# Normalised rows of a transformer block written by ScalarE instead of VectorE

**Trace summary.** One profiled execution on the slowest core, in us unless ns is written; L12 is line 12 of the kernel. 1 busy time (PEld: TensorE's weight loads), 2 busy tenths in 40 slices (PEclk: granted clock), 3 DMA queues, 4 the chain that ended last, 5 costly groups with the idle time before them and its releaser, 6 DMA issues.

```text
span 972.8 us, 15462 instructions
## 1 busy us (share of the span) xinstructions
PE 895.7 (92%) x4822; PEld 484.9 (50%) x4823; DVE 639.5 (66%) x994; ACT 440.8 (45%) x723; POOL 624.1 (64%) x344
## 2 busy tenths in 40 slices
PE   3676899999989999799999999999999999998698
PEld 2454788878778777433333333333333333322487
DVE  5855655454535667468777687777778777776465
ACT  1551223222222222266666666666666666665100
POOL 2550279833523000089999999999999999999300
PEclk9997999999989999899999999999999999999799
DMA  6798732133361112212121221112332432100462
GB/s 217 210 269 294 246 132 76 49 113 113 113 178 49 44 39 60 69 36 77 44 72 34 61 67 55 53 52 61 98 105 66 109 91 68 39 30 26 130 208 74
DMA packets 128908, 95.57 MB, mean 98 GB/s; under 512 B 33168, under 2 KB 119440, under 8 KB 128848
## 3 DMA queue, kind: packets, MB, share of 16 engines
q1 hardware_dynamic: 112752, 65.04, 23.2%
q10 hardware_dynamic: 11360, 15.08, 4.6%
q0 software_dynamic: 4736, 14.68, 4.6%
HBM read 55.05 MB, written 39.71 MB: 97 GB/s over the span
## 4 chain that ended last, share of the span: by engine, by line
PE 81%; DVE 5%; issue 5%; DMA 4%; SPq 1%; ACT 1%; POOL 1%; ACTq 1%; POOLq 0%; DVEq 0%
PE ps L1241 26%; PE ps_s L1229 11%; PE ps_f L1098 9%; PE ps L1119 9%; PE ps_f L1220 6%; PE ps_s L1293 6%; PE ps_s L1098 4%; PE ps L1195 3%; PE ps_f L1105 2%; PE ps L1187 2%; DMA xt_in<-xd 2%; DMA kd<-wrk 2%; PE ps L1210 1%; PE ps_s L1080 1%; DVE wts L832 1%
## 5 line engine op out<-in xcount | busy, mean ns | idle before, releaser
L922 DVE TENSOR_REDUCE mpart<-ps_f 128x2 f32<-128x1024 f32 x240 | 288.4, 1211 | 116.0 <-PE ps_f L1220 109.4
L694 ACT ACTIVATE big<-ps_s 128x1024 f32<-128x1024 f32 x256 | 261.7, 1022 | 127.8 <-PE ps_s L1229 111.3
L521 POOL TENSOR_TENSOR big<-big 128x1024 f32<-128x1024 f32 x128 | 298.9, 2368 | 6.5 <-ACT big L694 6.1
L1241 PE MATMUL ps<-big,mid 128*64 128x512 f32 x1024 | 278.4, 622 | 4.0 <-ACT r_eq L669 0.4
L526 POOL TENSOR_TENSOR big<-big 128x1024 f32<-128x1024 f32 x64 | 150.9, 2361 | 122.1 <-ACT big L694 121.9
L1229 PE MATMUL ps_s<-QT_r,KT_r 64*128 64x512 f32 x512 | 128.8, 500 | 16.4 <-ACT big L694 11.3
L1229 PEld LDWEIGHTS ps_s<-QT_r,KT_r 64*128 64x128 f32 x512 | 48.1, 184 | 184.3 <-ACT big L694 160.0
L1241 PEld LDWEIGHTS ps<-big,mid 128*64 128x64 f32 x1024 | 51.9, 135 | 98.3 <-issue 97.4
L1220 PE MATMUL ps_f<-KT_r,QT_r 64*128 64x512 f32 x480 | 95.6, 395 | 0.0
L1098 PE MATMUL ps_f<-big_r,xT_hi 128*128 x232 | 76.8, 412 | 0.0
L1119 PE MATMUL ps<-big_r,wrk_r 128*128 x312 | 62.1, 297 | 6.0 <-issue 2.6
(11 more groups left out here) (156 smaller groups left out, 1314.8 us busy)
## 6 DMA issues: line engine op xcount, KB each, us to landing
qd<-wrk SPq DMA_DIRECT2D x16, 512.0 KB, 3.3
mid<-qd SPq DMA_DIRECT2D x32, 256.0 KB, 3.0
cd<-big SPq DMA_DIRECT2D x32, 256.0 KB, 2.1
big<-cd SPq DMA_DIRECT2D x14, 512.0 KB, 5.2
yd<-wrk SPq DMA_DIRECT2D x55, 128.0 KB, 1.7
xt_in<-xd SPq DMA_DIRECT2D x39, 128.0 KB, 2.0
big<-L_ffn_expert_gate_up ACTq DMA_DIRECT2D x4, 1024.0 KB, 5.1
big<-L_ffn_expert_gate_up POOLq DMA_DIRECT2D x4, 1024.0 KB, 6.3
```

What stands on the lines that cost most here:

```text
L521: nc.gpsimd.tensor_tensor(o, o, probs[:, kt, :, :], ALU.add).then_inc(t_add, 1)
L694: nc.scalar.activation(probs[:, kt, :, :], ps_s[:, :].rearrange("p (h q) -> p h q", h=2), ACT.Exp, scale=SCALE).then_inc(t_e, 1)
L922: V.tensor_reduce(mpart[:, v % 2, 4 * qt:4 * qt + 4].rearrange("p (e k) -> p e k", k=2)[:, :, kc], ps_f[kc][:, :].rearrange("p (e k) -> p ...
L1241: last = mm(ps_ctx[e * DV:(e + 1) * DV, :], v_nat[:, lu // 4 % 2, kt, :], probs[:, kt, e, :], start=kt == 0, stop=kt == 7)
```

**Starting point.**

| | before |
|---|---|
| time, median of 3 runs | 974.76 us (974.38 to 974.93) |
| profiled execution: its own time / its span | 974.66 / 972.8 us |
| busy in the span: TensorE matmul, VectorE, GpSimd, ScalarE | 895.7, 639.5, 624.1, 440.8 us |
| mean granted TensorE clock | 0.977 of full speed |
| chain that ended last, by engine | PE 81%, DVE 5%, issue 5%, DMA 4% |

**Reference program.**

```python
def _layernorm(x, axis=-1, eps=1e-05):
    m = jnp.mean(x, axis=axis, keepdims=True)
    v = jnp.var(x, axis=axis, keepdims=True)
    return (x - m) / jnp.sqrt(v + eps)

x = L0_attn_x                        # (2, 1024, 256), fp32
xn = _layernorm(x, axis=-1)
x = x + attention(xn) + ffn(xn)
# attention: 16 query heads, 4 key/value heads, RoPE on q and k, softmax, output projection and bias
# ffn: a base gated MLP for all tokens, and 8 experts of the same shape, the best 2 of each token
```

**Patch.** VectorE no longer writes the normalised rows. It computes a shift per token, minus the mean times the reciprocal, for all tiles of a group in one instruction. ScalarE writes the rows as `Identity(x * rstd + shift)`, one activation per tile, in place. For the first three groups ScalarE does so right after the square root; for the pairs from tile 8 on it does so after the outputs of the next odd tile.

```diff
+        shift = sb("shift", [P, NT])
...
+        s_shift = sem("shift_done")
...
+            def scale_x(first, n):
+
+                act.wait_ge(s_shift, first + n)
+                for t in range(first, first + n):
+                    nc.scalar.activation(xs[:, t, :], xs[:, t, :], ACT.Identity, bias=shift[:, t:t + 1],
+                                         scale=rstd[:, t:t + 1]).then_inc(a_xn, 1)
+
             std_of(0, 4)
+            scale_x(0, 4)
             std_of(4, 2)
+            scale_x(4, 2)
             std_of(6, 2)
+            scale_x(6, 2)
...
                     a_out(t, h, 16 + 48 * q)
                     if h == 0:
                         std_of(8 + 2 * q, 2)
+                    else:
+                        scale_x(8 + 2 * q, 2)
...
                 dve.wait_ge(s_rstd, tiles[-1] + 1)
-                for t in tiles:
-                    nc.vector.tensor_scalar(xs[:, t, :], xs[:, t, :], mv[:, t, 0:1], rstd[:, t:t + 1],
-                                            ALU.subtract, ALU.mult).then_inc(a_xn, 1)
+                nc.vector.scalar_tensor_tensor(shift[:, some], mv[:, some, 0], -1.0, rstd[:, some],
+                                               ALU.mult, ALU.mult).then_inc(s_shift, len(tiles))
```

**After the run.** The edit hardly moved the run time (-0.34%).

The changed kernel takes 970.96 us, median of six runs (970.35 to 972.42), against 974.57 us for the kernel before in the same comparison: ratio 0.9966, 95% interval 0.9953 to 0.9979. It is faster by 0.34%.

The account below looks back on a forecast made before the run. VectorE was taken to pace the first half of the first stage, stores the second, and a mostly TensorE chain the rest. Gains of 2.35 us from four pairs and 0.1 at the start gave 974.76 - 2.45 = 972.3 us, range 970.5 to 974.6.

Parts of the forecast that it names:

- VectorE's time between the ropes: First half of the first 70 us: VectorE sets the pace, 7.42 us between ropes of tiles 5 and 7, hardly idle.
- The net per pair: Four pairs computed between ropes: one gains 0.95 us, one nothing, two about 0.7 each, together 2.35 us.
- VectorE's own saving: In each pair between ropes, rows of 1.16 us give way to a shift, saving VectorE about 0.95 us.
- the shift: VectorE's two-column operation replacing the row writes, estimated at 0.2 us, as long as the square root of that size.
- ScalarE's write: ScalarE's two row writes per pair, about 0.38 us each, judged by copies of this size.
- ScalarE's order: Writes stand ahead of the next base-weight copy, transposed-tile copy and square root VectorE waits for, so not all saving counts.
- The start: VectorE begins the second pair's statistics earlier, four ScalarE writes delay the first transposes; 0.1 us gained.
- The gain was kept to the end of the stage: Second half of the stage: transfers busy 0.94 of the time, tiles paced by stores, which start earlier and keep the gain.
- The table reload: Rival: scale-and-shift function and square root share no table; 13 x 1.28 = 16.6 us on ScalarE, about 983 us; slower 0.09.

Follow-up runs that it names:

- the first four experiments: Changed kernel with ScalarE writing tiles 0 to 7 only, 974.55 us; four pairs only, 972.79; writes moved later, 971.01; extra VectorE operations in each pair, 977.84.
- the second run of the change: The changed kernel unedited, measured again beside the kernel before on another chip: 973.14 against 975.75 us, ratio 0.9976.

**Why the prediction was right.**

The forecast was 972.3 us, 2.45 us less than before. Measured were 3.6 us less in the first comparison (ratio 0.9966, 0.9953 to 0.9979) and 2.6 us less in a second, on another chip than the first four experiments (0.9976, 0.9965 to 0.9987). The work on the sixteen token tiles is the first stage; ScalarE's copy of a tile's roped rows, its output copy, serves as a mark in it, and a load of ScalarE's table ends it. This stage became 2.31 us shorter in one profile of the change and 2.60 us in another.

**The main cause is VectorE's time between the ropes of the four pairs of tiles from 8 on.** With ScalarE writing only these pairs the stage ended 2.33 us earlier and the kernel took 972.79 against 974.62 us; with ScalarE writing only the first eight tiles the stage ended 0.28 us earlier and the kernel took the time of before (974.55 us). The two make 2.61 us, and the whole change brought 2.60 us in its second profile. With the change in place and VectorE loaded again with two operations of the old write's shape in each pair, the stage ended 2.47 us later than before the change and the kernel took 977.84 us.

**The net per pair was close; the sizes inside it were not.** The forecast was that one pair gains 0.95 us, one nothing and two about 0.7 us each. From one odd tile's output copy to the next (the first from tile 0 to tile 1) the kernel before needed 4.38, 6.64, 7.41 and 7.41 us, the second run of the change 3.51, 6.74, 6.74 and 6.74 us: gains of 0.87, -0.10, 0.67 and 0.67 us, together 2.11 us of the 2.35 forecast. VectorE's own saving was put at 0.95 us in each pair. From its reciprocal to the next rope it needed 1.27 to 1.36 us before and 0.42 to 0.49 us in the second run of the change, a saving of 0.78 to 0.87 us: the shift, put at 0.2 us, took 0.23 to 0.30 us there, and it began 0.27 us after the reciprocal, where the rows had begun after 0.20. In the last two pairs the wait for the square root grew from 0.40 to 0.51 us besides, which leaves the 0.67. ScalarE's write was priced at the 0.38 us of a plain copy of this size and took 0.59 us; that step was mis-sized, too. The Trainium skill, "ScalarE: Activation LUTs", section "What ACT_TABLE_LOAD costs", puts each per-partition pointer operand at about 93 ns: 186 ns, 0.833 ns for each of 256 elements and two pointers make an estimate of 585 ns. The trace agrees with 592 ns.

**ScalarE's order takes back what was forecast that it would.** In the second of the four pairs VectorE's wait for the square root went from 0.50 us to 1.40 and 1.70 us in the two profiles of the change, and the gain to nothing. In the second of them ScalarE had no gap from tile 1's output copy at 23.06 us to that square root at 27.35 us, and its two writes are 1.08 us of this. With the writes moved into ScalarE's wait for the next odd rope, the last three distances became 5.87, 6.54 and 6.55 us, and the stage ended 1.20 us sooner than in the second profile of the change (1.49 us sooner than in the first). That kernel took 971.01 us, and no run sets it beside the change itself, so a gain in the time of the whole kernel is not shown.

**The start gave more than forecast.** Put at 0.1 us, it was about 0.3. Tile 0's output copy came 0.42 us earlier in the first profile of the change (19.93 to 19.51 us) and 0.38 us in the second, but there the first rows of `x` had also landed 0.13 and 0.06 us earlier. Counted from VectorE's first statistics, this copy came after 15.10 us in the kernel before and with ScalarE writing only the pairs, and after 14.78 to 14.81 us in all profiles with ScalarE writing the first eight tiles. So 0.24 us too much for the pairs and 0.2 us too little for the start nearly cancelled in the forecast of 2.45 us, and that the sum came so close is in part luck.

**A lower clock hid part of the gain in the first profile.** There two later pairs took 6.83 and 6.97 us where the second profile has 6.74, with TensorE's granted clock at 0.76 in the window from 33 to 40 us against 1.00; tile 5's copy there waited for a projection, not for the rope. In the second profile tile 7 is 2.49 us ahead of before.

**The gain was kept to the end of the stage, as forecast.** From tile 7's copy to tile 15's the kernel needs 23.32 us before and 23.22 and 23.21 us in the two profiles of the change, mostly paced by stores: in the kernel before, ScalarE's output copies from tile 9 on waited 1.17 to 1.79 us each for one. The table reload, forecast as the strongest way to the other side, did not occur: one load of 1.28 us serves the square roots and the writes. The Trainium skill, "ScalarE: Activation LUTs", section "Table sets: the hidden batching unit", says that cheap functions such as copy and identity are in every set, and the trace agrees.

Where the first comparison's 3.6 us exceed the stage's 2.3 to 2.6, the cause stays open. Nothing of the change is shown to be behind it: from the table load to the end the kernel before needed 902.25 us and the two profiles of the change 902.36 and 901.65 us, and single runs of the kernel before spread over 4.2 us (972.45 to 976.67). The intervals of the two comparisons, 2.0 to 4.6 and 1.3 to 3.4 us, overlap. The later stages differ by themselves: with ScalarE writing only the pairs they took 904.28 us in the profiled execution.

**What to carry to other kernels.**

When work leaves a busy engine for one that waits, the gain is what the path that runs back and forth between the two gets shorter, not what the busy engine saves, and the place in the receiving engine's order is part of the price. Here the first stage was 1.2 us shorter when the writes of three pairs stood in a wait of ScalarE instead of ahead of what VectorE needs next. Price an activation with scale and bias per partition by its own form, 0.59 us for 256 columns here, not by the 0.38 us of a copy. Where the change is a few tenths of a per cent, a mark at the end of its stage tells more than the end time: here the stage was known to about 0.3 us and single runs only to 4 us.

**What the runs showed of the hardware that was not expected.**

The changed kernel had a TensorE clock of 0.76 of full speed in the window from 33 to 40 us in one profile and 1.00 in the other. In the profile with the dip TensorE had been idle for 2.10 us before its projection at 33.17 us; in the other it had been idle for 2.10 us before the one at 33.21 us and kept 1.00. What made the difference is not shown.

VectorE's two operations on 128 by 256 elements took 0.74 us at 12.02 us, with GpSimd idle, and 1.16 us at 43.06 us, where GpSimd operations began at 43.01 and 43.29 us (all in the kernel before). The Trainium skill, "SBUF — State Buffer", section "SBUF: two separate sides", says that the two engines share a pair of ports, which a GpSimd operation, or a VectorE operation in a two-port mode, holds for a whole instruction; the trace fits that, and no run here took GpSimd's operation away. Without that lengthening each pair would have had about 0.4 us less to gain, an estimate from these two numbers.
